# Adaptive-norm FFN on one core: the ternary weight's build on VectorE alone, its loads swapped, and one output tile behind the last block's third passes

## The chip, the cores and the metric

One core of a Trainium2 chip. The metric is the device time of one execution in microseconds; below it stands beside the profiled execution's own time and its span (first to last instruction).

## The reference

Everything is float32. `x` is 16 batches of 256 tokens by 512; `cond` is 16 by 256; the weights are `W3` (256 by 512), `W2` (512 by 512), `weight` and `rram` (512 by 512 each).

```python
q_emb = relu(q @ W3 + b3)                       # q is cond_1024
v_sum = sum(v, axis=1, keepdims=True)           # v is x, n = 256 tokens
h = relu(((n * v + v_sum) * q_emb[:, None, :]) @ W2 + b2)
x_q = where(h > 0.33, 0.5, where(h < -0.33, -0.5, 0.0))
w_q = where(weight > 0.2, 0.6, where(weight < -0.2, -0.6, 0.0))
out = x + einsum('bsd,od->bso', x_q, w_q + rram)
```

Since `h` is not negative, `x_q` is 0.5 where `h` is above 0.33 and 0 elsewhere.

## The kernel before

The 16 batches are taken two at a time, as 8 blocks of 512 tokens. A block's first product is `hid_ps[m]` (four PSUM banks, 128 hidden columns by 512 tokens each), its second is `out_ps[c]` (four banks, 128 tokens by 512 outputs each). Every engine runs a program written out by hand in fixed order, and semaphores tie them together; what is written first on an engine runs first, and a waiting instruction holds everything behind it.

- **VectorE (DVE)** turns the tokens into columns (`transpose_batch`), sums some batches, masks off the lower bits (`cut(n)` for batch n, `cut_w2`), forms the third part (`differ`), compares the first product with the threshold (`hidden(b, m)`) and adds the second product to `x` (`finish(b, c)`). In between it builds the second product's weight: the ternary part plus `rram`, in halves of 128 x 1024 elements (`add_ternary(h)`), then `transpose_weight(h)` and, after ScalarE's rounding (`upper_weight`), `lower_weight(h)`.
- **GpSimd (POOL)** forms the lower parts: `w2_lo` (line 278), then four multiplications of `rram` by 1/0.6 (line 283), then `x_lo` of batches 4 and 5 (`split`, line 293), then `w2_df` (line 301), then `x_lo` of the other batches.
- **ScalarE (ACT)** scales the tokens (`scale`), rounds the upper parts (`upper`), rescales the two-pass sums in PSUM (`turn`) and thresholds the first two blocks (`threshold`).
- **TensorE (PE)** computes blocks 0 and 1 directly from `xT` and `w2_sb` (lines 674 to 686). From block 2 on the first product is three passes of 16 matmuls: `upper_pass` (line 635, needs `x_hi`), `lower_pass` (line 641, needs `x_lo`), and `third_pass` (line 649, needs `x_df` and `turn`). `project(b, c, ...)` (line 666) is the second product of tile c of block b, 8 matmuls; it needs the hidden values of block b and the weight (`wT_lo`, `wT_hi`). In each block's turn TensorE does upper, lower, then the four `project` of the block before, then the third passes. In block 2's turn it has two blocks to project: block 0 (in two halves of columns, `COLS[0]` and `COLS[1]`, the first of which needs only `lower_weight(0)`) and block 1.
- **SyncE (SP)** issues the loads and stores; `rram` goes out ahead of `weight` (lines 239 to 242), and the loads of `x` for the residual of blocks 1 and 2 wait until the weight's staging tiles are free.

At the end, block 7's four third passes are followed by the projections of block 7, which wait for `hidden(7, 3)`.

Of the kernel before, what the change touches and what calls it, by code (L numbers as in the profile page):

```python
# [5 lines left out]
def adaln_ffn_kernel(  # L6
# [11 lines left out]


# [9 lines left out]
    ALU = mybir.AluOpType  # L29
# [6 lines left out]
    BLK = 32  # L36
    QUADS = P // BLK
# [38 lines left out]
    with ctx:  # L76
# [39 lines left out]
        def blocks_view(tiles):  # L116
            return x_res[:, tiles].rearrange("p i d -> p (i d)").rearrange("p (n f) -> p n f", f=FQ)

        w_in = blocks_view(slice(0, TILES))
        r_in = blocks_view(slice(TILES, 2 * TILES))  # L120
        w2_cut = x_cut[:].rearrange("p h k n -> p (h k n)").rearrange("p (k m c) -> p k m c", k=KD, m=KD)
# [63 lines left out]
        s_r_over = sem("rram_over_weight_scale")  # L185
        s_upper = sem("weight_above_added")
        s_ternary = sem("weight_below_less_sum")
# [17 lines left out]
        def _(sp):  # L205
# [33 lines left out]
            for q in range(QUADS):  # L239
                sp.dma_start(r_in[q * BLK:(q + 1) * BLK], rram_split[q]).then_inc(s_r, DMA)  # L240
            for q in range(QUADS):
                sp.dma_start(w_in[q * BLK:(q + 1) * BLK], weight_split[q]).then_inc(s_w, DMA)
# [5 lines left out]
            sp.wait_ge(s_ternary, 2)  # L248
# [22 lines left out]
        def _(pool):  # L271
# [8 lines left out]

            pool.wait_ge(s_r, QUADS * DMA)
            for r in range(0, OB, OB // 4):
                nc.gpsimd.tensor_scalar(r_in[:, r:r + OB // 4], r_in[:, r:r + OB // 4], 1.0 / SC_W, None, ALU.mult  # L283
                                        ).then_inc(s_r_over, 1)
# [130 lines left out]
        def _(dve):  # L415
# [94 lines left out]
            def finish(b, c):  # L510
                tile = x_res[:, res_tile(b, c)]
                dve.wait_ge(s_x_res[b], DMA)
                dve.wait_ge(s_out_ps, TILES * b + c + 1)
                nc.vector.scalar_tensor_tensor(tile, out_ps[c][:], -SC_X * SC_W, tile, ALU.mult, ALU.add).then_inc(s_out, 1)  # L514

            def add_ternary(h):
                rows = slice(h * OB // 2, (h + 1) * OB // 2)
                dve.wait_ge(s_w, QUADS * DMA)
                dve.wait_ge(s_r_over, 2 * (h + 1))
                nc.vector.scalar_tensor_tensor(r_in[:, rows], w_in[:, rows], TH_W, r_in[:, rows],  # L520
                                               ALU.is_gt, ALU.add).then_inc(s_upper, 1)
                dve.wait_ge(s_upper, h + 1)
                nc.vector.scalar_tensor_tensor(r_in[:, rows], w_in[:, rows], -TH_W, r_in[:, rows],
                                               ALU.is_lt, ALU.subtract).then_inc(s_ternary, 1)

            def transpose_weight(h):
                rows = slice(h * OB // 2, (h + 1) * OB // 2)
                dve.wait_ge(s_ternary, h + 1)
                nc.vector.transpose(wT[:, :, COLS[h]].rearrange("p j (n t) -> p n j t", t=BLK),
                                    r_in[:, rows].rearrange("p n (r j) -> p n j r", r=BLK)).then_inc(s_wT, 1)  # L530
# [30 lines left out]
            add_ternary(0)  # L561
            cut(5)
            add_ternary(1)
# [20 lines left out]
            for b in range(DIRECT + 1, BLOCKS):  # L584
# [15 lines left out]
                finish(b - 1, 3)  # L600
                for m in range(KD - 1):
                    hidden(b, m)
            hidden(BLOCKS - 1, 3)
            last = BLOCKS - 1
            for c in range(TILES - 1):
                finish(last, c)
            for h, cols in enumerate(COLS):
# [3 lines left out]
                                               -SC_X * SC_W, tile, ALU.mult, ALU.add).then_inc(s_out, 1)  # L611

        @block.tensor
        def _(pe):
# [77 lines left out]
            for b in range(DIRECT, BLOCKS):  # L692
# [9 lines left out]
                for c in range(TILES):  # L702
                    project(b - 1, c, out_ps[c], every).then_inc(s_out_ps, 1)
                for m in range(KD):
                    third_pass(b, m)
            last = BLOCKS - 1
# [28 lines left out]
```

## Time and profile before

| | us |
|---|---|
| runs of the kernel, median (lowest to highest of 3) | 172.37 (172.34 to 173.12) |
| the profiled execution, its own time | 171.52 |
| its span | 169.7 |
| busy: PE / DVE / ACT / POOL | 161.6 / 119.9 / 96.5 / 59.7 |

The span's share of busy time is 95% on TensorE, 71% on VectorE, 57% on ScalarE and 35% on GpSimd, and TensorE's granted clock is 1.00 of full speed throughout. The chain of waits gives 71% of the span to PE, 12% to POOL and 10% to DVE. These are averages over stages; the rows further down are read stage by stage.

### The profile page before, as it was taken

What the parts mean: (1) busy time and instruction counts of PE and PEld (TensorE: products, weight loads), DVE (VectorE), ACT (ScalarE), POOL (GpSimd) and SP (SyncE); (2) the same over time, 40 slices, a digit from 0 to 9 for tenths busy, and PEclk for the clock granted to TensorE, in tenths of its full rate; (3) what the DMA queues carried; (4) which work ended last, traced back from release to release, by engine and by line L of the source; (5) the groups of instructions that cost most, each with busy time, mean ns of one, the idle gap of its engine ahead of it and who ended that gap; (6) DMA issues with size and microseconds to landing.
All of it is one profiled execution on the core that took longest, in us unless ns stands there. A gap on an engine that the chain in (4) does not pass through costs nothing.

```text
span 169.7 us, 2209 instructions
## 1 busy us (share of the span) xinstructions
PE 161.6 (95%) x704; PEld 133.8 (79%) x704; DVE 119.9 (71%) x151; ACT 96.5 (57%) x220; POOL 59.7 (35%) x74
## 2 busy tenths in 40 slices
PE   7989999997599999999999999999999999999793
PEld 2888997775489888888888888888888888888583
DVE  3589989899977899974699358944891567035432
ACT  2154699959938996398906983398619700500000
POOL 3000029999994097061504260155106230000000
DMA  5999999999970659704990199205800391014023
GB/s 169 240 251 241 256 214 218 227 226 237 320 256 0 244 167 291 291 0 130 252 363 2 65 234 370 77 4 157 337 2 0 134 298 66 0 62 167 23 111 137
DMA packets 31340, 29.01 MB, mean 171 GB/s; under 512 B 1728, under 2 KB 22496, under 8 KB 31328
## 3 DMA queue, kind: packets, MB, share of 16 engines
q1 hardware_dynamic: 30256, 28.07, 60.9%
q10 hardware_dynamic: 1008, 0.79, 1.5%
q8 instruction: 6, 0.10, 0.3%
q14 instruction: 6, 0.05, 0.1%
q0 software_dynamic: 64, 0.00, 0.0%
HBM read 20.47 MB, written 8.39 MB: 170 GB/s over the span
## 4 chain that ended last, share of the span: by engine, by line
PE 71%; POOL 12%; DVE 10%; issue 1%; DVEq 0%
PE out_ps L666 34%; PE hid_ps L641 13%; PE hid_ps L649 13%; PE hid_ps L635 11%; POOL x_lo L293 5%; POOL w_lo L278 4%; POOL x_res L283 4%; DVE xT L424 3%; DVE x_sum L439 2%; DVE x_cut L464 1%; DVE coef L441 1%; DVE x_sum L477 1%; DVE xT L454 1%; PE hid_ps L666 1%; DVE q_emb L435 0%
## 5 line engine op out<-in xcount | busy, mean ns | idle before, releaser
L293 POOL TENSOR_TENSOR x_lo<-xT,x_cut 128x256 fp32r<-128x256 f32 x48 | 38.0, 826 | 54.7 <-DVE x_cut L491 54.7
L666 PE MATMUL out_ps<-wT_lo,hid 128*128 128x512 f32 (+1 forms) x144 | 50.8, 363 | 0.9 <-issue 0.9
L666 PE MATMUL out_ps<-wT_hi,hid 128*128 128x512 f32 (+1 forms) x144 | 50.7, 363 | 0.0
L514 DVE SCALAR_TENSOR_TENSOR x_res<-out_ps,x_res 128x512 f32<-128x512 f32 x31 | 21.3, 689 | 35.3 <-PE out_ps L666 35.3
L321 ACT ACTIVATE xT<-xT,coef,q_scale 128x256 f32<-128x256 f32 x64 | 33.5, 594 | 6.1 <-DVE coef L441 5.9
L666 PEld LDWEIGHTS out_ps<-wT_lo,hid 128*128 128x128 f32 x144 | 27.2, 189 | 5.5 <-issue 1.3
L424 DVE STREAM_TRANSPOSE xT<-x_in 128x1024 f32<-128x1024 f32 x15 | 30.5, 2041 | 0.7 <-PE hid_ps L679 0.7
L666 PEld LDWEIGHTS out_ps<-wT_hi,hid 128*128 128x128 f32 x144 | 27.2, 189 | 4.3
L349 ACT ACTIVATE hid_ps<-hid_ps 128x512 f32<-128x512 f32 x24 | 13.4, 571 | 28.9 <-PE hid_ps L641 28.9
L328 ACT ACTIVATE junk<-xT,q_emb 128x256 bf16<-128x256 f32 x44 | 21.8, 496 | 6.2 <-DVE xT L424 6.2
L641 PE MATMUL hid_ps<-x_lo,w_lo 128*128 128x512 f32 x96 | 22.9, 390 | 1.7 <-POOL x_lo L293 1.7
L635 PE MATMUL hid_ps<-x_hi,w_hi 128*128 128x512 f32 x96 | 22.9, 390 | 0.9 <-ACT x_hi L345 0.9
L649 PE MATMUL hid_ps<-x_df,w_df 128*128 128x512 f32 x96 | 22.7, 389 | 0.0
L641 PEld LDWEIGHTS hid_ps<-x_lo,w_lo 128*128 128x128 f32 x96 | 17.9, 188 | 5.8 <-POOL x_lo L293 2.1
L635 PEld LDWEIGHTS hid_ps<-x_hi,w_hi 128*128 128x128 f32 x96 | 17.9, 188 | 5.3 <-ACT x_hi L345 1.6
L649 PEld LDWEIGHTS hid_ps<-x_df,w_df 128*128 128x128 f32 x96 | 18.0, 188 | 3.7
L507 DVE TENSOR_SCALAR hid<-hid_ps,th_col 128x512 fp32r<-128x512 f32 x24 | 17.8, 748 | 3.1 <-PE hid_ps L649 2.3
L345 ACT CAST x_hi<-x_cut 128x1024 fp32r<-128x1024 f32 x12 | 12.5, 1044 | 5.6 <-DVE x_cut L491 5.6
L500 DVE SCALAR_TENSOR_TENSOR x_df<-x_lo,x_cut 128x1024 fp32r<-128x1024 f32 x12 | 14.6, 1220 | 0.0
L278 POOL TENSOR_TENSOR w_lo<-w_sb,x_cut 128x256 fp32r<-128x256 f32 x8 | 6.7, 887 | 22.0 <-DVE x_cut L464 22.0
L686 PE MATMUL out_ps<-xT,w_sb 128*128 128x512 f32 x32 | 13.9, 593 | 0.0
L686 PEld LDWEIGHTS out_ps<-xT,w_sb 128*128 128x128 f32 x32 | 9.8, 310 | 3.6
(51 smaller groups left out, 129.2 us busy)
## 6 DMA issues: line engine op xcount, KB each, us to landing
x_res<-in_x SPq DMA_DIRECT2D x8, 1024.0 KB, 6.7
out<-x_res SPq DMA_DIRECT2D x31, 256.0 KB, 2.2
x_in<-in_x SPq DMA_DIRECT2D x20, 256.0 KB, 5.0
x_in<-in_x SPq DMA_DIRECT2D x20, 128.0 KB, 5.1
w_sb<-in_L_cond_W SPq DMA_DIRECT2D x5, 256.0 KB, 5.9
x_res<-in_L_ffn_rram_variation SPq DMA_DIRECT2D x4, 256.0 KB, 5.8
x_res<-in_L_ffn_weight SPq DMA_DIRECT2D x4, 256.0 KB, 6.8
w_sb<-in_L_cond_W ACTq DMA_DIRECT2D x1, 256.0 KB, 2.8
```

The costliest lines, as they stand in the source:

```text
L293: nc.gpsimd.tensor_tensor(x_lo[:, s, k, cols], xT[:, s, k, cols], x_cut[:, n % 2, k], ALU.subtract).then_inc(s_x_lo, 1)
L321: nc.scalar.activation(part, part, ACT.Identity, bias=coef[:, n, k:k + 1], scale=q_scale[:, n, k:k + 1]).then_inc(s_xs, 1)
L328: nc.scalar.activation(junk[:, k], xT[:, s, k, cols], ACT.Identity, scale=q_emb[:, n, k:k + 1], accum_out=coef[:, n, k:k + 1]).then_inc(s_ ...
L424: nc.vector.transpose(xT[:, s, :, cols].rearrange("p j (n t) -> p n j t", t=BLK), x_in[:, p % SLOTS, b * NB:(b + 1) * NB].rearrange("p n ( ...
L500: nc.vector.scalar_tensor_tensor(x_df[:, s, :, cols], x_lo[:, s, :, cols].bitcast(F32), -A, x_cut[:, n % 2], ALU.mult, ALU.add).then_inc(s ...
L507: nc.vector.tensor_scalar(hid[:, b % 2, m], hid_ps[m][:], th_col[:, m:m + 1], None, ALU.is_lt).then_inc(s_hid, 1)
L514: nc.vector.scalar_tensor_tensor(tile, out_ps[c][:], -SC_X * SC_W, tile, ALU.mult, ALU.add).then_inc(s_out, 1)
L635: nc.tensor.matmul(hid_ps[m][:], w2_hi[:, k, m], x_hi[:, b % 2, k], start=(k == 0), stop=False)
L641: mm = nc.tensor.matmul(hid_ps[m][:], w2_lo[:, k, m], x_lo[:, b % 2, k], start=False, stop=(k == KD - 1))
L649: mm = nc.tensor.matmul(hid_ps[m][:], w2_df[:, k, m], x_df[:, b % 2, k], start=False, stop=(k == KD - 1), skip_group_check=True)
L666: mm = nc.tensor.matmul(bank[:, cols], hid[:, b % 2, k, c * P:(c + 1) * P], w[:, k, cols], start=(k == 0 and w is wT_lo), stop=(k == KD - ...
L686: mm = nc.tensor.matmul(out_ps[m][:], chunk_columns(w2_sb[:, k], m), xT[:, 1, k], start=(k == 0), stop=(k == KD - 1))
```

## The change

The weight is no longer divided by 0.6 ahead of its sum. Each half of it is built on VectorE by three operations: a compare (`w < -0.2`, written to `wT`, which is not in use yet), a compare and subtraction (`(w > 0.2) - below`, in place), and a multiply and add (`0.6 * ternary + rram`). The four GpSimd multiplications are gone; `rram` is needed one operation later, and `weight` is loaded ahead of it. `cut(5)` stands between the second and the third operation of the first half. Both transposes of the weight now wait for both halves, because the compare's result lies in `wT`. The factor in `finish` becomes 0.5 instead of -0.3.

At the end, the projection of block 6's last tile, `project(6, 3)`, moves behind block 7's third passes, and `finish(6, 3)` behind `hidden(7, 3)`.

```diff
@@ SP
             for q in range(QUADS):
+                sp.dma_start(w_in[q * BLK:(q + 1) * BLK], weight_split[q]).then_inc(s_w, DMA)
+            for q in range(QUADS):
                 sp.dma_start(r_in[q * BLK:(q + 1) * BLK], rram_split[q]).then_inc(s_r, DMA)
-            for q in range(QUADS):
-                sp.dma_start(w_in[q * BLK:(q + 1) * BLK], weight_split[q]).then_inc(s_w, DMA)
...
-            sp.wait_ge(s_ternary, 2)
+            sp.wait_ge(s_wsum, 2)
             load_res(1)
@@ POOL
-            pool.wait_ge(s_r, QUADS * DMA)
-            for r in range(0, OB, OB // 4):
-                nc.gpsimd.tensor_scalar(r_in[:, r:r + OB // 4], r_in[:, r:r + OB // 4], 1.0 / SC_W, None, ALU.mult
-                                        ).then_inc(s_r_over, 1)
@@ DVE
+        w_below = wT[:].rearrange("p j n -> p (j n)").rearrange("p (n f) -> p n f", f=FQ)
-            def add_ternary(h):
+            def compare_weight(h):
                 rows = slice(h * OB // 2, (h + 1) * OB // 2)
                 dve.wait_ge(s_w, QUADS * DMA)
-                dve.wait_ge(s_r_over, 2 * (h + 1))
-                nc.vector.scalar_tensor_tensor(r_in[:, rows], w_in[:, rows], TH_W, r_in[:, rows],
-                                               ALU.is_gt, ALU.add).then_inc(s_upper, 1)
-                dve.wait_ge(s_upper, h + 1)
-                nc.vector.scalar_tensor_tensor(r_in[:, rows], w_in[:, rows], -TH_W, r_in[:, rows],
-                                               ALU.is_lt, ALU.subtract).then_inc(s_ternary, 1)
+                nc.vector.tensor_scalar(w_below[:, rows], w_in[:, rows], -TH_W, None, ALU.is_lt).then_inc(s_below, 1)
+                dve.wait_ge(s_below, h + 1)
+                nc.vector.scalar_tensor_tensor(w_in[:, rows], w_in[:, rows], TH_W, w_below[:, rows],
+                                               ALU.is_gt, ALU.subtract).then_inc(s_ternary, 1)
+
+            def sum_weight(h):
+                rows = slice(h * OB // 2, (h + 1) * OB // 2)
+                dve.wait_ge(s_r, QUADS * DMA)
+                dve.wait_ge(s_ternary, h + 1)
+                nc.vector.scalar_tensor_tensor(r_in[:, rows], w_in[:, rows], SC_W, r_in[:, rows],
+                                               ALU.mult, ALU.add).then_inc(s_wsum, 1)
 
             def transpose_weight(h):
-                dve.wait_ge(s_ternary, h + 1)
+                dve.wait_ge(s_wsum, 2)
...
             cut(4)
-            add_ternary(0)
+            compare_weight(0)
             cut(5)
-            add_ternary(1)
+            sum_weight(0)
+            compare_weight(1)
+            sum_weight(1)
             transpose_weight(0)
             transpose_weight(1)
...
                 finish(b - 1, 2)
-                finish(b - 1, 3)
+                if b < BLOCKS - 1:
+                    finish(b - 1, 3)
                 for m in range(KD - 1):
                     hidden(b, m)
             hidden(BLOCKS - 1, 3)
+            finish(BLOCKS - 2, 3)
@@ PE
-                for c in range(TILES):
+                for c in range(TILES - 1):
                     project(b - 1, c, out_ps[c], every).then_inc(s_out_ps, 1)
+                if b < BLOCKS - 1:
+                    project(b - 1, TILES - 1, out_ps[TILES - 1], every).then_inc(s_out_ps, 1)
                 for m in range(KD):
                     third_pass(b, m)
+            project(BLOCKS - 2, TILES - 1, out_ps[TILES - 1], every).then_inc(s_out_ps, 1)
```

VectorE where the weight is built, before (`x_res` holds both staging tiles, `weight` and `rram`; L491 is `cut`, L520 and L523 are `add_ternary`, L529 and L535 are the weight's transposes and `lower_weight`):

```order
46 L491 TENSOR_SCALAR x_cut<-xT 128x1024
47 L520 SCALAR_TENSOR_TENSOR x_res<-x_res 128x1024
48 L523 SCALAR_TENSOR_TENSOR x_res<-x_res 128x1024
49 L491 TENSOR_SCALAR x_cut<-xT 128x1024
50 L520 SCALAR_TENSOR_TENSOR x_res<-x_res 128x1024
51 L523 SCALAR_TENSOR_TENSOR x_res<-x_res 128x1024
52 L529 STREAM_TRANSPOSE wT<-x_res 128x8x4x32 x2
53 L535 TENSOR_TENSOR wT_lo<-wT,wT_hi 128x4x256 x2
```

The same place on VectorE now (L485 is `cut`, L513 and L515 are `compare_weight`, L522 is `sum_weight`):

```order
46 L485 TENSOR_SCALAR x_cut<-xT 128x1024
47 L513 TENSOR_SCALAR wT<-x_res 128x1024
48 L515 SCALAR_TENSOR_TENSOR x_res<-x_res,wT 128x1024
49 L485 TENSOR_SCALAR x_cut<-xT 128x1024
50 L522 SCALAR_TENSOR_TENSOR x_res<-x_res 128x1024
51 L513 TENSOR_SCALAR wT<-x_res 128x1024
52 L515 SCALAR_TENSOR_TENSOR x_res<-x_res,wT 128x1024
53 L522 SCALAR_TENSOR_TENSOR x_res<-x_res 128x1024
54 L528 STREAM_TRANSPOSE wT<-x_res 128x8x4x32 x2
55 L534 TENSOR_TENSOR wT_lo<-wT,wT_hi 128x4x256 x2
```

Two operations more stand between `cut(4)` and the transposes; four two-input operations stay four.

GpSimd's program from the lower parts of `W2` to those of the last batches, before:

```order
9 L278 TENSOR_TENSOR w_lo<-w_sb,x_cut 128x256 x8
10 L283 TENSOR_SCALAR x_res<-x_res 128x512 x4
11 L293 TENSOR_TENSOR x_lo<-xT,x_cut 128x256 x8
12 L301 TENSOR_TENSOR w_df<-w_hi,w_lo 128x256 x8
13 L293 TENSOR_TENSOR x_lo<-xT,x_cut 128x256 x40
```

The same place on GpSimd now:

```order
9 L277 TENSOR_TENSOR w_lo<-w_sb,x_cut 128x256 x8
10 L287 TENSOR_TENSOR x_lo<-xT,x_cut 128x256 x8
11 L295 TENSOR_TENSOR w_df<-w_hi,w_lo 128x256 x8
12 L287 TENSOR_TENSOR x_lo<-xT,x_cut 128x256 x40
```

The four multiplications between `w2_lo` and the first `x_lo` are gone; nothing else moves there.

TensorE in the last block's turn now, from the end of `project(6, 2)` to the start of `project(6, 3)` (L669 is `project`, L652 the third passes, each row with its PSUM bank):

```order
369 L669 MATMUL out_ps2<-wT_hi,hid 128x512
370 L652 MATMUL hid_ps0<-x_df,w2_df 128x512 x4
371 L652 MATMUL hid_ps1<-x_df,w2_df 128x512 x4
372 L652 MATMUL hid_ps2<-x_df,w2_df 128x512 x4
373 L652 MATMUL hid_ps3<-x_df,w2_df 128x512 x4
374 L669 MATMUL out_ps3<-wT_lo,hid 128x512
```

Before, the eight matmuls into `out_ps3` stood ahead of the first third pass, and block 7's own projection into `out_ps0` followed the last one directly.

## Rows read from the trace of the kernel before

**Rows 1.** Chain that ended last, pieces in order: start us, us, what.

```profile
...
31.15 6.05 POOL x_res L283 x4
37.19 8.07 POOL x_lo L293 x8
...
45.31 3.92 PE hid_ps L641 x16
49.23 14.95 PE out_ps L666 x96
...
154.85 3.63 PE hid_ps L649 x16
158.48 0.89 issue
159.37 6.68 PE out_ps L666 x32
```

**Rows 2.** Timeline of VectorE, 32 to 50 us: start us, us, engine, line, operation.

```profile
...
32.02 0.16 DVE L479 TENSOR_TENSOR coef<-x_sum,q_emb 128x4 f32<-128x4 f32 x1
32.54 1.19 DVE L491 TENSOR_SCALAR x_cut<-xT 128x1024 int32<-128x1024 int32 x1 [0.36 <-issue]
34.30 1.54 DVE L520 SCALAR_TENSOR_TENSOR x_res<-x_res 128x1024 f32<-128x1024 f32 x1 [0.57 <-POOL x_res L283]
35.88 1.52 DVE L523 SCALAR_TENSOR_TENSOR x_res<-x_res 128x1024 f32<-128x1024 f32 x1
37.31 1.21 DVE L491 TENSOR_SCALAR x_cut<-xT 128x1024 int32<-128x1024 int32 x1
38.45 1.74 DVE L520 SCALAR_TENSOR_TENSOR x_res<-x_res 128x1024 f32<-128x1024 f32 x1
40.23 1.65 DVE L523 SCALAR_TENSOR_TENSOR x_res<-x_res 128x1024 f32<-128x1024 f32 x1
41.80 3.99 DVE L529 STREAM_TRANSPOSE wT<-x_res 128x1024 f32<-128x1024 f32 x2
45.70 1.33 DVE L535 TENSOR_TENSOR wT_lo<-wT,wT_hi 128x1024 fp32r<-128x1024 f32 x1
```

**Rows 3.** Timeline of ScalarE, 33 to 48 us.

```profile
...
33.24 2.08 ACT L321 ACTIVATE xT<-xT,coef,q_scale 128x256 f32<-128x256 f32 x4
...
47.02 1.04 ACT L378 CAST wT_hi<-wT 128x1024 fp32r<-128x1024 f32 x1
```

**Rows 4.** Timeline of all engines, 0 to 40 us: a TensorE row.

```profile
...
24.82 13.91 PE L686 MATMUL out_ps<-xT,w_sb 128*128 128x512 f32 x32
```

**Rows 5.** Timeline of TensorE, 44.8 to 49.3 us.

```profile
...
49.07 0.28 PE L666 MATMUL out_ps<-wT_lo,hid 128*128 128x256 f32 x1
```

**Rows 6.** Costliest groups: counts | busy us, mean ns | idle before, releaser.

```profile
...
L500 DVE SCALAR_TENSOR_TENSOR x_df<-x_lo,x_cut 128x1024 fp32r<-128x1024 f32 x12 | 14.6, 1220 | 0.0
```

**Rows 7.** Groups by line and form of GpSimd, 70 to 130 us.

```profile
...
L293 POOL TENSOR_TENSOR x_lo<-xT,x_cut 128x256 fp32r<-128x256 f32 x28 | 19.9, 746 | 43.9 <-DVE x_cut L491 43.9
```

**Rows 8.** Line 242, the weight's four loads: duration, first and last start, landing.

```profile
...
L242 SPq DMA_DIRECT2D x_res<-in_L_ffn_weight x4: 1105/1152/1609, 21.4 to 25.4; - x4
...
DMA to landing us min/median/max: 6.8/6.8/7.5
```

**Rows 9.** Timeline of VectorE, 58 to 67 us.

```profile
...
62.09 0.68 DVE L491 TENSOR_SCALAR x_cut<-xT 128x1024 int32<-128x1024 int32 x1
...
65.80 1.39 DVE L507 TENSOR_SCALAR hid<-hid_ps,th_col 128x512 fp32r<-128x512 f32 x2
```

**Rows 10.** Timeline of ScalarE, 58 to 100 us.

```profile
...
59.02 2.07 ACT L321 ACTIVATE xT<-xT,coef,q_scale 128x256 f32<-128x256 f32 x4
```

**Rows 11.** Timeline of all engines, 157.6 to 159.7 us.

```profile
...
157.41 1.07 PE L649 MATMUL hid_ps<-x_df,w_df 128*128 128x512 f32 x4
...
158.51 0.75 DVE L507 TENSOR_SCALAR hid<-hid_ps,th_col 128x512 fp32r<-128x512 f32 x1 [0.16 <-PE hid_ps L649]
...
159.67 0.39 PE L666 MATMUL out_ps<-wT_hi,hid 128*128 128x512 f32 x1
```

More of the change, by code:

```diff
@@ L184, in adaln_ffn_kernel @@
         s_out = sem("out_tile_ready")
-        s_r_over = sem("rram_over_weight_scale")
-        s_upper = sem("weight_above_added")
-        s_ternary = sem("weight_below_less_sum")
+        s_below = sem("weight_below_compared")
+        s_ternary = sem("weight_ternary_ready")
+        s_wsum = sem("weight_summed")
         s_wT = sem("weight_transposed")
@@ L513, in finish @@
                 dve.wait_ge(s_out_ps, TILES * b + c + 1)
-                nc.vector.scalar_tensor_tensor(tile, out_ps[c][:], -SC_X * SC_W, tile, ALU.mult, ALU.add).then_inc(s_out, 1)
-            def add_ternary(h):
+                nc.vector.scalar_tensor_tensor(tile, out_ps[c][:], SC_X, tile, ALU.mult, ALU.add).then_inc(s_out, 1)
+            def compare_weight(h):
                 rows = slice(h * OB // 2, (h + 1) * OB // 2)
                 dve.wait_ge(s_w, QUADS * DMA)
-                dve.wait_ge(s_r_over, 2 * (h + 1))
-                nc.vector.scalar_tensor_tensor(r_in[:, rows], w_in[:, rows], TH_W, r_in[:, rows],
-                                               ALU.is_gt, ALU.add).then_inc(s_upper, 1)
-                dve.wait_ge(s_upper, h + 1)
-                nc.vector.scalar_tensor_tensor(r_in[:, rows], w_in[:, rows], -TH_W, r_in[:, rows],
-                                               ALU.is_lt, ALU.subtract).then_inc(s_ternary, 1)
+                nc.vector.tensor_scalar(w_below[:, rows], w_in[:, rows], -TH_W, None, ALU.is_lt).then_inc(s_below, 1)
[8 more added lines that the diff above has]
+                                               ALU.mult, ALU.add).then_inc(s_wsum, 1)
             def transpose_weight(h):
                 rows = slice(h * OB // 2, (h + 1) * OB // 2)
-                dve.wait_ge(s_ternary, h + 1)
+                dve.wait_ge(s_wsum, 2)
                 nc.vector.transpose(wT[:, :, COLS[h]].rearrange("p j (n t) -> p n j t", t=BLK),
@@ L610, in _ @@
                 nc.vector.scalar_tensor_tensor(tile, out_ps[TILES - 1][:, cols] if h == 0 else hid_ps[0][:, cols],
-                                               -SC_X * SC_W, tile, ALU.mult, ALU.add).then_inc(s_out, 1)
+                                               SC_X, tile, ALU.mult, ALU.add).then_inc(s_out, 1)
         @block.tensor
```

## The prediction

> **What bounds the kernel now.** I read the chain of waits first, then the timelines of the stretch in which the chain is not TensorE's. In the chain [rows 1] the reader is to see two halves. Up to 45.31 us it runs through GpSimd: four multiplications of `rram` (6.05 us), then the eight `x_lo` pieces of batches 4 and 5 (8.07), which release TensorE's first lower passes. From 45.31 to the end every piece is a TensorE piece that adjoins the one before, but for one gap of 0.89 us at 158.48, ahead of block 7's own projections. So only two things pay: an earlier start of that unbroken row, and closing the gap. A stall put into the row costs in full.
>
> The timeline of VectorE [rows 2] shows the second line that runs beside GpSimd's: `cut(4)` at 32.54, four weight operations of 1.52 to 1.74 us with `cut(5)` among them, transposes at 41.80, `lower_weight(0)` from 45.70 to 47.03. TensorE's first `project` follows at 49.07 [rows 5], when the lower passes are through; the weight had been ready 2.0 us. That 2.0 us is the most by which VectorE's line may slip unseen today, and it disappears once the lower passes come sooner.
>
> **The change, part by part.**
>
> *GpSimd without its multiplications.* Taken alone this frees 6.05 us of the chain. How much arrives at TensorE is set by what is next. TensorE's direct products of block 1 run without a break to 38.73 (24.82 + 13.91, [rows 4]). Upper and lower passes are 16 matmuls each at 3.63 us a group [rows 1], so the lower passes cannot end before about 38.7 + 7.25 = 45.95, against 48.95 now (45.31 + 3.63). The most that the head can give is 3.0 to 3.1 us. `x_lo` must be ready by 42.3: GpSimd starts after `cut(4)` and its eight pieces take 8.07 at the disturbed pace, so about 33.4 to 41.5. That is in time. The rounding of `x_hi` for batch 5 follows `cut(5)` and is done near 37.6 (36.57 + 1.04, the duration of such a rounding, [rows 3]), in time for 38.7 too.
>
> *VectorE's line.* I put the new order at the measured durations. A row's successor starts some 0.08 us before the row ends where it waits for nothing, and 0.04 after it where it waits for the result (35.88 behind 34.30 + 1.54, [rows 2]). Today `cut(4)` starts 0.36 us late with GpSimd's multiplication under way; with GpSimd idle it starts at 32.10 and takes 0.68, as batch 7's does alone [rows 9]. First compare: VectorE is at it (32.72) before GpSimd gets its first `x_lo` piece, so 0.69, to 33.41. No row shows this compare; the nearest is `cut`, the same engine operation at the same 128 x 1024 float32, from 0.68 alone to 1.21 beside GpSimd (`cut(5)`, [rows 2]). The dearest it could be is the 1.54 of a two-input operation. Second compare 33.45, at 1.70 to 35.15. I take 1.70 for all four two-input operations, since GpSimd runs `x_lo` pieces beside them as it does beside the 1.74 and 1.65 of [rows 2]; alone such an operation takes 1.22 [rows 6]. `cut(5)` needs batch 5 scaled, which ScalarE ends at 35.32 [rows 3] as today; so 35.36 to 36.57. First sum 36.50 to 38.20; compare 38.12 to 39.33 at the disturbed 1.21; subtraction 39.37 to 41.07; second sum 41.11 to 42.81; transposes at 42.85. That is 1.05 later than 41.80. `lower_weight(0)` then ends at 48.08, and TensorE's first `project` starts at about 48.1. Against 49.07 that gains 0.95, less some 0.05 because it now starts out of a wait: **0.9**. The lower passes end at 45.95, so a new wait of about 2.1 us for `wT_lo` stands there: VectorE's line has taken GpSimd's place.
>
> Bounds of this term: with all four two-input operations at 1.22 and compare and cut at 0.68, the line is faster than TensorE's floor and the gain is 3.1. With the compares at 1.54 and the rest at 1.74, the transposes slip by another 1.1 and the gain is about -0.2.
>
> The Trainium skill, page "SBUF — State Buffer", section "Who interferes with whom", says that a VectorE instruction with two SBUF inputs and a GpSimd instruction that reads SBUF exclude each other, and that the later one waits for the whole of the earlier one. The 1.74 and 1.65 of [rows 2], against 1.22 alone, show a delay of about 0.45, less than the 0.746 of a whole GpSimd piece [rows 7]; by the rule at its full price the sum would be the third rival's.
>
> *Weight ahead of `rram` in SP's queue.* The first compare needs `weight` at 32.7, now four places earlier. `rram` takes the place that `weight` had: issued by 25.4, landed by 25.4 + 7.5 = 32.9 [rows 8], needed at 36.5. Nothing, with 3.6 us of cover.
>
> *Both transposes wait for both halves.* VectorE is in order and the first transpose already stood behind the second half; only the 0.12 for a wait on the last result, counted above. SP's load of block 1's residual tiles moves with it by 1 us; the tiles are used only behind all of block 0's projections.
>
> *What slips behind VectorE's line.* Behind `lower_weight(1)` stand the transposes of batches 6 and 7, then ScalarE's work on them. `lower_weight(1)` waits for ScalarE's rounding, 48.06 today [rows 3] and 1.05 later, so it ends near 50.5; its user, the second column half, starts at 48.1 + 3.84 (32 matmuls, each 0.12) = 51.9: covered by 1.4. (64 such matmuls and 32 at 0.227 make the 14.95 of [rows 1].) ScalarE's scaling of batch 7 ends at 61.09 [rows 10], then 62.14, so `cut(7)` starts at 62.18 instead of 62.09 [rows 9]. Through `finish`, the transpose of batch 8 and `finish(1, 3)` it carries `hidden(2, 0)` from 66.55 (half of the 1.39 behind 65.80, and the usual overlap) to 66.64. Block 3's first upper pass wants it at 67.81 today (64.18 + 3.63: the end of the 14.95 of [rows 1], then third passes) and at 66.9 then. Covered by 0.25, the thinnest place of the forecast.
>
> *The last block.* `project(6, 3)`, eight matmuls or 1.8 us, now stands between the third passes and `project(7, 0)`. `hidden(7, 3)` ends at 158.51 + 0.75, 0.78 after the last third pass [rows 11], so it is hidden. The gap in the row of matmuls is more than 0.89 when start is set against start: the four at 157.41 step by 0.227, the next but one was due at 158.55 and stands at 159.67 [rows 11]. That gives **1.1**, with 0.9 as its low bound. The moved `finish(6, 3)` falls before `finish(7, 0)` and its store some 5 us ahead of the last: nothing.
>
> *Sum*: 0.9 + 1.1 = 2.0. The profiled execution took 171.52 (span 169.7), so 169.5 (span 167.7). The runs' median of 172.37 lies 0.85 above it; the same step from there gives 170.4, which is what I forecast for the median.
>
> **The rivals.** What a measurement of this kernel can tell from no change is about 0.5%, 0.86 us.
>
> 1. *Faster still (20%)*: without the multiplications VectorE is less disturbed than I take it. For it: `differ` averages 1.22 over twelve. Against: GpSimd is busy through the whole stretch in both kernels. At 1.3 to 1.4 a two-input operation the line is 1.2 to 1.8 shorter, so the head gives 2.1 to 2.7 and the time is 168.6 to 169.2.
> 2. *The weight's wait is thin at block 3 (7%)*: the 0.25 us cover of `hidden(2, 0)` fails by some tenths and block 3 starts late by them; 170.7 to 171.1.
> 3. *Full exclusion (12%)*: each two-input operation waits for a whole GpSimd piece, 1.22 + 0.746 = 1.97, and the second compare and `cut(5)` take 0.68 + 0.746. Three of the four count in full (the first has the wait for ScalarE to hide in), so 3 x 0.27 + 2 x 0.22 = 1.25 more, and the head gives -0.3. Only the last block's 1.1 is left, less 0.3: 171.5, about no change.
> 4. *The last block gives nothing (3%)*: the gap is marked as issue, not as a wait for VectorE, so it might belong to the start of the projections itself. Against: it ends 0.1 after `hidden(7, 3)`. Then 171.5.
> 5. *Slower (4%)*: `rram`, now behind `weight`, lands late and the first sum waits, with the transposes behind it. It decides from a landing at 36.5 + 2.0 = 38.5 on, 5.6 after the last of today's in that place [rows 8]; by 0.5% slower it is at 39.4, and at 41 the time is 174.9.
>
> **How the numbers follow.** The forecast's own case (the head gives 0.4 to 1.6, the last block 0.9 to 1.1) has 54% and 169.7 to 171.1. All cases with 8 in 10 between them reach from rival 1 to rival 3, and the bounds of the head term (-0.2 to 3.1) with them: 168.7 to 171.6. Faster by over 0.5% are the forecast, rivals 1 and 2 and a little of 3 and 4, 82%; within 0.5% most of 3 and 4, 14%; slower 4%.
>
> **What would show it.** In the changed profile: the chain's early GpSimd part shorter, with VectorE's weight operations in it; TensorE's lower passes from about 42.3 with hardly a wait; a TensorE wait of 1 to 3 us for `wT_lo` that ends near 48.1; three weight operations a half at 0.7 to 1.2, 1.7 and 1.7; no gap above 0.1 us after block 7's third passes; no TensorE wait at block 3. I am wrong if the compares cost as much as two-input operations, if the four two-input operations are far from 1.7 on either side, or if TensorE waits again between 48 and the end.

## The result: 1.0 us faster, half of the forecast

| | before | changed |
|---|---|---|
| median of 14 executions each, us | 172.19 | 171.21 |
| lowest, highest | 171.56, 173.12 | 170.11, 174.31 |
| profiled execution: own time, span | 171.52, 169.7 | 170.11, 168.3 |

The ratio is 0.9937 with a 95% interval of 0.9912 to 0.9962: a gain of 1.0 us, 0.6%, inside the stated range, where 2.0 was forecast. Medians here are over all executions; ratios and intervals leave disturbed ones out. The profiled execution of the kernel before is not one of the 14; that of the changed kernel is, and it is also the fastest of them. From profile to profile the span fell by 1.4 us. The difference between the 1.4 and the 1.0 is the subject of the first experiments.

What the profile after shows. The page's busy times of the changed kernel, as share of the span and number of instructions:

```profile
...
PE 161.3 (96%) x704; PEld 133.8 (79%) x704; DVE 121.1 (72%) x153; ACT 96.4 (57%) x220; POOL 55.8 (33%) x70
```

The chain of waits of the changed kernel, start, duration and what; it no longer goes through GpSimd's multiplications but through VectorE's weight operations, and then, unlike [rows 1], through block 2's work up to block 3:

```profile
...
41.42 1.59 DVE x_res L522
...
43.03 2.03 DVE wT L528
...
62.25 0.04 DVE x_cut L485
...
66.47 0.67 DVE hid L501
...
67.28 3.92 PE hid_ps L638 x16
...
152.79 3.63 PE hid_ps L652 x16
156.42 8.21 PE out_ps L669 x40
```

From the third passes at 152.79 to the projections at 156.42 the pieces adjoin: the gap of [rows 1] is gone. But TensorE's row, unbroken from 45.31 us in [rows 1], now starts anew at 67.28, out of a wait.

VectorE's timeline of the changed kernel, which answers to [rows 2] (L485 `cut`, L513 and L515 the compares, L522 the sum):

```profile
...
32.71 0.69 DVE L485 TENSOR_SCALAR x_cut<-xT 128x1024 int32<-128x1024 int32 x1 [0.36 <-issue]
33.32 0.69 DVE L513 TENSOR_SCALAR wT<-x_res 128x1024 f32<-128x1024 f32 x1
34.04 1.63 DVE L515 SCALAR_TENSOR_TENSOR x_res<-x_res,wT 128x1024 f32<-128x1024 f32 x1
35.62 1.19 DVE L485 TENSOR_SCALAR x_cut<-xT 128x1024 int32<-128x1024 int32 x1
36.74 1.75 DVE L522 SCALAR_TENSOR_TENSOR x_res<-x_res 128x1024 f32<-128x1024 f32 x1
38.41 1.22 DVE L513 TENSOR_SCALAR wT<-x_res 128x1024 f32<-128x1024 f32 x1
39.66 1.65 DVE L515 SCALAR_TENSOR_TENSOR x_res<-x_res,wT 128x1024 f32<-128x1024 f32 x1
41.42 1.58 DVE L522 SCALAR_TENSOR_TENSOR x_res<-x_res 128x1024 f32<-128x1024 f32 x1
43.03 3.96 DVE L528 STREAM_TRANSPOSE wT<-x_res 128x1024 f32<-128x1024 f32 x2
46.91 1.24 DVE L534 TENSOR_TENSOR wT_lo<-wT,wT_hi 128x1024 fp32r<-128x1024 f32 x1
```

The compare takes 0.69 alone and 1.22 beside GpSimd, the two-input operations 1.58 to 1.75, the transposes start at 43.03 against 42.85 forecast. Only the first row disagrees: `cut(4)` still starts 0.36 us late, now with GpSimd idle, and stands at 32.71 where 32.10 was forecast.

GpSimd's timeline of the changed kernel at the same place:

```profile
...
33.48 10.78 POOL L287 TENSOR_TENSOR x_lo<-xT,x_cut 128x256 fp32r<-128x256 f32 x8 [2.12 <-DVE x_cut L485]
```

The eight `x_lo` pieces take 10.78 us, not the 8.07 of [rows 1]. Piece by piece the reason shows. GpSimd in the kernel before, two pieces beside `cut(5)`, two beside two-input operations, and one of the last four, beside the transposes:

```profile
...
37.16 1.94 POOL L293 TENSOR_TENSOR x_lo<-xT,x_cut 128x256 fp32r<-128x256 f32 x2
...
39.07 3.40 POOL L293 TENSOR_TENSOR x_lo<-xT,x_cut 128x256 fp32r<-128x256 f32 x2
...
43.14 0.73 POOL L293 TENSOR_TENSOR x_lo<-xT,x_cut 128x256 fp32r<-128x256 f32 x1
```

GpSimd in the changed kernel, single pieces beside a two-input operation, beside a compare, and beside a transpose:

```profile
...
37.36 1.72 POOL L287 TENSOR_TENSOR x_lo<-xT,x_cut 128x256 fp32r<-128x256 f32 x1
...
39.04 1.18 POOL L287 TENSOR_TENSOR x_lo<-xT,x_cut 128x256 fp32r<-128x256 f32 x1
...
43.54 0.72 POOL L287 TENSOR_TENSOR x_lo<-xT,x_cut 128x256 fp32r<-128x256 f32 x1
```

A piece takes 0.73 us beside a transpose, about 1.15 beside a `cut` or a compare, and 1.72 beside a two-input operation. Before, two of the eight met a two-input operation and four met only transposes; now four meet a two-input operation and one a transpose.

TensorE's timeline, which answers to [rows 5]:

```profile
...
44.32 3.92 PE L644 MATMUL hid_ps<-x_lo,w_lo 128*128 128x512 f32 x16 [1.71 <-POOL x_lo L287]
48.21 0.39 PE L669 MATMUL out_ps<-wT_lo,hid 128*128 128x256 f32 x1
```

All engines of the changed kernel around the first projection, the weight load's row:

```profile
...
48.21 0.19 PEld L669 LDWEIGHTS out_ps<-wT_lo,hid 128*128 128x128 f32 x1 [0.39 <-DVE wT_lo L534]
```

TensorE's lower passes wait 1.71 us for `x_lo` and start at 44.32, and the first projection follows at 48.21 (forecast 48.1, before 49.07). It is held by `wT_lo` too (46.91 + 1.24 = 48.15), but only by a few tenths: both lines arrive together.

### The profile page after: what moved, and what is told of

It reads as the page before. It is cut to its first block, busy times and chain, and to the rows that moved or that the text cites. A ratio compares the mean times of both kernels' runs of the same rounds, so it can differ in the third digit from the quotient of the medians.

```text
span 168.3 us, 2207 instructions
## 1 busy us (share of the span) xinstructions
PE 161.3 (96%) x704; PEld 133.8 (79%) x704; DVE 121.1 (72%) x153; ACT 96.4 (57%) x220; POOL 55.8 (33%) x70
## 4 chain that ended last, share of the span: by engine, by line
PE 58%; ACT 17%; DVE 15%; issue 4%; DVEq 0%
PE out_ps L669 25%; PE hid_ps L638 11%; PE hid_ps L644 11%; PE hid_ps L652 11%; ACT xT L315 7%; DVE xT L418 5%; ACT junk L322 4%; ACT hid L364 2%; DVE x_res L522 2%; DVE x_sum L433 2%; ACT hid L367 2%; ACT w_hi L357 1%; DVE wT L528 1%; DVE x_res L515 1%; ACT hid_ps L343 1%
## 5 line engine op out<-in xcount | busy, mean ns | idle before, releaser
L287 POOL TENSOR_TENSOR x_lo<-xT,x_cut 128x256 fp32r<-128x256 f32 x48 | 40.1, 869 | 58.1 <-DVE x_cut L485 50.4
L669 PE MATMUL out_ps<-wT_lo,hid 128*128 128x512 f32 (+1 forms) x144 | 50.8, 363 | 0.0
L669 PE MATMUL out_ps<-wT_hi,hid 128*128 128x512 f32 (+1 forms) x144 | 50.7, 362 | 0.0
L669 PEld LDWEIGHTS out_ps<-wT_lo,hid 128*128 128x128 f32 x144 | 27.2, 189 | 4.6 <-DVE wT_lo L534 0.4
L669 PEld LDWEIGHTS out_ps<-wT_hi,hid 128*128 128x128 f32 x144 | 27.2, 189 | 4.2
L652 PE MATMUL hid_ps<-x_df,w_df 128*128 128x512 f32 x96 | 22.7, 389 | 0.0
L652 PEld LDWEIGHTS hid_ps<-x_df,w_df 128*128 128x128 f32 x96 | 18.0, 188 | 3.7
```

The lines of the kernel that those rows point to most:

```text
L287: nc.gpsimd.tensor_tensor(x_lo[:, s, k, cols], xT[:, s, k, cols], x_cut[:, n % 2, k], ALU.subtract).then_inc(s_x_lo, 1)
L652: mm = nc.tensor.matmul(hid_ps[m][:], w2_df[:, k, m], x_df[:, b % 2, k], start=False, stop=(k == KD - 1), skip_group_check=True)
L669: mm = nc.tensor.matmul(bank[:, cols], hid[:, b % 2, k, c * P:(c + 1) * P], w[:, k, cols], start=(k == 0 and w is wT_lo), stop=(k == KD - ...
```

## The experiments

The granted clock was recorded for nearly every execution. It separates the executions of one kernel, so here it stands for all kernels that ran ("full" is a mean granted clock of 0.995 or more; spans in us; for the kernel before, all executions run beside the experiments):

| kernel | executions | below 0.995 | median span at full clock | median span below |
|---|---|---|---|---|
| before | 61 | 16 | 170.1 | 170.65 |
| changed (first runs and repeat) | 26 | 14 | 168.5 | 170.05 |
| new head only | 12 | 8 | 169.75 | 171.9 |
| new last block only | 12 | 2 | 168.8 | 169.85 |
| changed, `cut(5)` late | 11 | 2 | 169.1 | 170.65 |
| before, `cut(5)` early | 6 | 6 | - | 173.3 |
| changed, `cut(5)` late, `finish(1, 2)` first | 6 | 1 | 168.0 | 169.3 |
| changed, `rram` first | 12 | 5 | 169.3 | 170.9 |
| changed, sum without `rram` | 4 | 0 | 167.3 | - |
| changed, `finish(1, 2)` first | 6 | 4 | 168.8 | 171.65 |

**The changed kernel again** (no edit).

> The changed kernel once more. In its first profile the span fell by 1.4 us (169.7 to 168.3), while the medians fell by 1.0 and its executions fell into two groups: mean granted clock 1.00 with spans of 168.2 to 168.9, and 0.988 to 0.990 with 169.2 to 170.4. Theory A: the change itself brings the lower clock into some executions, by where TensorE stands idle; then both groups come again here, and the kernel before shows none below 0.995. Rival B: the lower clock comes with the chip or the hour; then the kernel before shows it as often. Ratio expected 0.990 to 0.996 under both.

Measured: 171.41 us, ratio 0.9939 (0.9906 to 0.9972). 6 of 12 executions had a clock of 0.99 or less. Half of Theory A held: both groups came again. The other half was wrong as written, since the kernel before has such executions too, 8 of the 34 then beside it. The profiled execution was one of the six, and shows where it happens. TensorE's timeline of this run, the lower passes:

```profile
...
46.84 5.44 PE L644 MATMUL hid_ps<-x_lo,w_lo 128*128 128x512 f32 x16 [2.43 <-POOL x_lo L287]
```

Its windows (length; busy us and instructions of PE, PEld, DVE, ACT, POOL; then the granted clock, DMA share and GB/s):

```profile
...
44.00:46.00 2.00, 0.41 (x2) 0.00 (x0) 1.97 (x2) 0.70 (x2) 2.00 (x2) 1.00 0.11 44
46.00:48.00 2.00, 1.16 (x3) 0.97 (x4) 2.00 (x2) 0.41 (x1) 2.00 (x4) 0.67 0.55 116
48.00:50.00 2.00, 2.00 (x7) 1.52 (x6) 2.00 (x2) 2.00 (x4) 2.00 (x4) 0.50 0.98 379
50.00:52.00 2.00, 2.00 (x10) 1.66 (x9) 0.83 (x2) 1.78 (x3) 2.00 (x3) 0.98 0.57 197
```

TensorE stood idle 2.43 us for `x_lo`. Then the granted clock is at its lower level (0.50, that is 1.2 GHz instead of 2.4) from within the 46 to 48 window to about 50, and the 16 lower passes take 5.44 us instead of 3.92: 1.5 us lost.

VectorE's timeline of the same run shows a second source of spread, the row of a 128 x 4 operation that took 0.16 and 0.17 us in the first two profiles (before and changed):

```profile
...
28.78 2.66 DVE L473 TENSOR_TENSOR coef<-x_sum,q_emb 128x4 f32<-128x4 f32 x1
```

It put VectorE's whole line 2.5 us later (`cut(4)` at 35.23), with nothing in the program to account for it. In the traces of the other eight experiments the same row takes 0.46 to 0.88 us, so the first two profiles are the short ones, and what stands ahead of `cut(4)` in them is not typical.

**The new head only.** The last block's edit undone:

```diff
-                for c in range(TILES - 1):
+                for c in range(TILES):
                     project(b - 1, c, out_ps[c], every).then_inc(s_out_ps, 1)
-                if b < BLOCKS - 1:
-                    project(b - 1, TILES - 1, out_ps[TILES - 1], every).then_inc(s_out_ps, 1)
...
-            project(BLOCKS - 2, TILES - 1, out_ps[TILES - 1], every).then_inc(s_out_ps, 1)
...
-                if b < BLOCKS - 1:
-                    finish(b - 1, 3)
+                finish(b - 1, 3)
...
-            finish(BLOCKS - 2, 3)
```

> The changed kernel with the last block in the order of before: only the weight's part of the change. Both profiles together say that the first projection moves from 49.07 to 48.2 and that 0.3 is given back at block 3, so this should gain 0.5 to 0.7 us (ratio 0.996 to 0.997), and its trace should again have the gap of 0.9 us after the last third pass. Rival (full exclusion between VectorE and GpSimd): no gain. If the lower clock comes from the head, its executions show it here as well and the ratio is 0.998 to 1.003.

Measured: 172.79 us, ratio 1.0005 (0.9969 to 1.0042). The weight's part gains nothing in the ratio (its median is 0.7 above the kernel before), and 8 of 12 executions were below full clock, the highest share so far. The forecast gain of 0.5 to 0.7 did not come; the ratio is where the expectation put it if the lower clock comes from the head. TensorE's windows of its profiled execution show a fall that lies ahead of the head's, too:

```profile
...
10.00:20.00 10.00, 10.00 (x38) 9.27 (x38) 9.48 (x24) 5.06 (x12) 0.00 (x0) 0.84 1.12 247
...
44.00:50.00 6.00, 3.95 (x12) 3.14 (x13) 5.84 (x4) 3.20 (x6) 6.00 (x7) 0.77 0.60 185
```

The 0.84 between 10 and 20 us stands where the change has touched nothing, and TensorE had been idle just 0.24 and 0.58 us there; no trace shows what brings that fall. So a count of executions below full clock is an upper bound of what the head does; the 0.77 of 44 to 50 is the head's. The last block's wait is back in TensorE's timeline:

```profile
...
161.72 0.47 PE L667 MATMUL out_ps<-wT_lo,hid 128*128 128x512 f32 x1 [0.89 <-issue]
```

**The new last block only.** The same edit made in the kernel before, with its head as it was.

> The kernel before with the last block in the new order: only that part of the change. Theory: 1.1 us less, 0.9 at least (ratio 0.9935 to 0.995), since TensorE's gap of 0.9 us and the slower first matmul behind it are filled. Rival: the gap belongs to the start of the projections and returns elsewhere; ratio 0.999 to 1.001. If the lower clock comes from the head of the changed kernel, all executions here stand at 0.995 or above.

Measured: 171.25 us, ratio 0.9939 (0.991 to 0.9968). The theory held, and that is all of the change's measured gain; at full clock the median span falls from 170.1 to 168.8, 1.3 us. The two profiles, laid on each other at the first projection (49.07 and 49.48 us, spans of 169.7 and 169.0), give 1.1. 10 of 12 executions were at full clock. The last statement of the expectation, that all would be, missed by two.

**`cut(5)` late.** In the changed kernel:

```diff
-            cut(5)
             sum_weight(0)
+            cut(5)
             compare_weight(1)
```

> The changed kernel with batch 5's mask (cut(5)) behind the first half's sum, where it stood relative to the weight's work before. cut(5) ends 1.7 us later, near 38.4, so x_hi of batch 5 is ready near 39.6 and the first upper pass waits 0.6 to 0.9 us; but GpSimd is still at batch 4's pieces at 38.4 and the lower passes wait for x_lo until 44.3 in any case. Theory: no difference from the changed kernel (within 0.3 us). Rival: the order matters because GpSimd goes idle without the mask; then the lower passes start up to 1 us later and the time is up to 1 us longer than the changed kernel's.

Measured: 171.49 us, ratio 0.9915 (0.9877 to 0.9952), beside the repeat's 171.41 and 0.9939; the intervals overlap. The theory of no difference held. 9 of 11 executions were at full clock, but with a median span of 169.1 against the changed kernel's 168.5: the late mask kept the clock up, and by itself made nothing measurably faster. TensorE's timeline here, upper and lower passes:

```profile
...
39.45 3.92 PE L638 MATMUL hid_ps<-x_hi,w_hi 128*128 128x512 f32 x16 [0.97 <-ACT x_hi L339]
44.16 3.92 PE L644 MATMUL hid_ps<-x_lo,w_lo 128*128 128x512 f32 x16 [0.79 <-POOL x_lo L287]
```

`x_lo` comes at the same time (44.16 against 44.32), so GpSimd did not go idle for want of the mask, and the rival is out. What the late mask does is to split TensorE's wait into two, 0.97 and 0.79 us, instead of one of 1.7 to 2.4.

**`cut(5)` early in the kernel before.** The mirror image, to test that reading:

```diff
             cut(4)
-            add_ternary(0)
             cut(5)
+            add_ternary(0)
             add_ternary(1)
```

> The kernel before with one thing moved: batch 5's mask, cut(5), ahead of the first half's weight operations instead of behind them. So far executions with a mean granted clock of 0.99 or less are 22 of 38 in the kernels with the new head, and 12 of 57 in the kernel before, the last-block-only kernel and the one with cut(5) late. Theory A: the clock falls because TensorE's upper passes come early and it then stands idle longer for x_lo (1.7 us before, 2.4 in two traces with the fall, 0.8 with cut(5) late). Here x_hi is ready by 37.9, the upper passes end near 42.5 and x_lo near 45.3, so the idle time grows to 2.7 us: most executions (8 of 12 or more) at 0.99 or less, and the median 0.5 to 1.5 us slower than before. Rival B: the clock falls for another reason in the new head (the loads' order, the three operations); then this kernel shows it no oftener than before and takes the same time within 0.3 us.

Measured: 175.22 us, ratio 1.0138 (1.0089 to 1.0187), 2.9 us slower by the medians, and all 6 executions at 0.99 or less. Theory A held in sign and mechanism; the size was twice the top of its range. TensorE's timeline:

```profile
...
46.41 6.06 PE L641 MATMUL hid_ps<-x_lo,w_lo 128*128 128x512 f32 x16 [4.30 <-POOL x_lo L293]
```

The windows of the same run:

```profile
...
44.00:46.00 2.00, 0.00 (x0) 0.00 (x0) 2.00 (x2) 1.05 (x2) 2.00 (x4) 0.55 0.93 170
46.00:48.00 2.00, 1.59 (x4) 1.31 (x5) 2.00 (x2) 2.00 (x4) 2.00 (x3) 0.50 0.97 370
48.00:50.00 2.00, 2.00 (x7) 1.52 (x6) 0.97 (x2) 1.13 (x2) 2.00 (x3) 0.50 0.87 223
50.00:52.00 2.00, 2.00 (x8) 1.65 (x7) 2.00 (x2) 0.00 (x0) 2.00 (x3) 0.74 0.76 295
```

The idle time is 4.30 us, more than the 2.7 expected: `x_hi` comes earlier and the lower passes start 1.1 us later than before. The clock falls while TensorE is still idle, and the lower passes take 6.06 us, 2.1 too many. One edit of the change, taken alone, costs 1.4%; in the trace these are 1.1 us of later start and 2.1 of slow passes, so not all of it is the clock.

**`cut(5)` late and `finish(1, 2)` first.** Both edits in the changed kernel:

```diff
             finish(1, 1)
-            cut(7)
             finish(1, 2)
+            cut(7)
             transpose_batch(8)
```

> The changed kernel with cut(5) behind the first sum, and with finish(1, 2) ahead of cut(7) in block 2. In the changed profile cut(7) waits 0.85 us for ScalarE and then takes 1.10 beside GpSimd, and hidden(2, 0) behind it lets TensorE wait 0.23 us at block 3. Theory: finish(1, 2) fills that wait, hidden(2, 0) comes 0.5 us sooner and the wait at block 3 is gone: 0.25 to 0.3 us less than with cut(5) late alone, spans of 167.9 to 168.3 at full clock, ratio to before about 0.989 to 0.991. Rival: the wait at block 3 has another cause (the transpose of batch 8 waits for something else) and stays.

Measured: 170.17 us, ratio 0.9862 (0.9817 to 0.9906) in 6 executions, 2.2 us below the 172.34 beside it and a little under the expected ratio. It is the fastest version that computes the whole output, and faster than the kernel before. Against the changed kernel it is likely faster but not shown to be: its interval ends where the repeat's begins (0.9906), and it has 6 executions. VectorE's timeline in block 2:

```profile
...
61.88 0.69 DVE L508 SCALAR_TENSOR_TENSOR x_res<-out_ps,x_res 128x512 f32<-128x512 f32 x1 [0.32 <-PE out_ps L669]
62.49 1.02 DVE L485 TENSOR_SCALAR x_cut<-xT 128x1024 int32<-128x1024 int32 x1
...
65.95 2.74 DVE L501 TENSOR_SCALAR hid<-hid_ps,th_col 128x512 fp32r<-128x512 f32 x4
```

`hidden(2, 0)` starts at 65.95 against 66.39 in the changed kernel, and TensorE's wait at block 3 is gone. Its trace and that of the last block alone, with `cut(4)` at 32.87 and 32.90 us, can be compared directly: spans of 168.0 and 169.0. So the head is worth 1.0 us where neither the clock nor block 3 takes it back.

**`rram` first.** The two loops of loads in SP's queue put back in the order of before, nothing else.

> The changed kernel with rram loaded ahead of the weight again. The first compare needs the weight at 33.3 and it landed by 32.9 in the profile before. Theory: at most 0.3 us of wait on VectorE ahead of the compare; the time within 0.3 us of the changed kernel's 171.2 to 171.4. Rival: the order of the loads is what keeps the compare on time, and VectorE waits 0.5 us or more, so that wT_lo, and the first projection with it, comes as much later.

Measured: 172.15 us, ratio 0.9947 (0.9904 to 0.999), against the changed kernel's 0.9937 and 0.9939. No wait stands ahead of the first compare in its trace. The median is 0.7 to 0.9 above the changed kernel's, so the expectation missed; what makes the difference stays open. The ratio and the trace give no cause to lay it on the order of the loads. Its profiled execution is of use otherwise. TensorE's timeline:

```profile
...
45.33 3.92 PE L644 MATMUL hid_ps<-x_lo,w_lo 128*128 128x512 f32 x16 [2.38 <-POOL x_lo L287]
```

Here TensorE was idle 2.38 us too, and the clock stayed at 1.00 and the passes at 3.92 us. An idle time of that length brings the lower clock in some executions and not in others.

**The sum without `rram`.** In the changed kernel the sum leaves out the addition of `rram`, so it has one input:

```diff
-                nc.vector.scalar_tensor_tensor(r_in[:, rows], w_in[:, rows], SC_W, r_in[:, rows],
-                                               ALU.mult, ALU.add).then_inc(s_wsum, 1)
+                nc.vector.tensor_scalar(r_in[:, rows], w_in[:, rows], SC_W, None, ALU.mult).then_inc(s_wsum, 1)
```

> The changed kernel with rram left out of the weight's sum: the third operation of each half is a multiplication with one input instead of a multiply-add with two. Same shape, same place. Theory (two-input operations and GpSimd's two-input pieces slow each other): the two sums fall from 1.75 and 1.58 to 0.7 to 1.2 us, and GpSimd's eight x_lo pieces, 10.8 us together in the changed kernel, fall below 10; x_lo and wT_lo then both come 1 us or more sooner, and the first projection moves from 48.2 to 46.5 to 47.5. If only wT_lo comes sooner and x_lo stays at 44.3, the first projection stays within 0.2 us of 48.1, which shows that x_lo alone binds. Rival: GpSimd's pieces are slow for another reason than VectorE and stay at 10.8.

Measured: 169.21 us, ratio 0.981 (0.9756 to 0.9863) in 4 executions, all at full clock. VectorE's timeline:

```profile
...
33.68 0.69 DVE L485 TENSOR_SCALAR x_cut<-xT 128x1024 int32<-128x1024 int32 x1 [0.36 <-issue]
...
37.71 1.22 DVE L522 TENSOR_SCALAR x_res<-x_res 128x1024 f32<-128x1024 f32 x1
...
41.85 1.04 DVE L522 TENSOR_SCALAR x_res<-x_res 128x1024 f32<-128x1024 f32 x1
```

GpSimd's timeline of the same run:

```profile
...
34.45 9.71 POOL L287 TENSOR_TENSOR x_lo<-xT,x_cut 128x256 fp32r<-128x256 f32 x8 [2.95 <-DVE x_cut L485]
```

The sums take 1.22 and 1.04, and the eight pieces 9.71 us instead of 10.78. `cut(4)` happened to start 0.97 us later in this execution than in the changed kernel's profile, so the two are set against each other from there: the first projection comes 48.1 - 33.7 = 14.4 us behind `cut(4)`, against 48.2 - 32.7 = 15.5. Read without this, the rows would mislead: lower passes at 44.2 and first projection at 48.1 stand where they stood in the changed kernel's profile, as if nothing but `wT_lo` had moved, but both lines come 1.1 us sooner behind `cut(4)`. VectorE's two-input operations do slow GpSimd's: 10.78 - 9.71 is the two pieces that now take 1.18 us instead of 1.72. 1.1 us of the head hangs on two of the four.

**`finish(1, 2)` first, alone.** The same swap in the changed kernel, `cut(5)` left early.

> The changed kernel with finish(1, 2) ahead of cut(7) and cut(5) left early. With cut(5) late as well, the spans were 167.8 to 168.5 in 5 of 6 executions. Theory: two separate costs. The wait of 0.23 us at block 3 is gone here too, so executions at full clock have spans of 167.8 to 168.3; but TensorE's wait for x_lo is as long as in the changed kernel, so about half of the executions or more still have a granted clock of 0.99 or less and spans of 169 and above, and the median stays 0.5 us or more above the version with both. Rival: the swap alone makes the gain and the clock does not matter; then the median is within 0.3 us of 170.2.

Measured: 172.96 us in 6 executions, beside 172.82 for the kernel before; there is no ratio. 4 of 6 were below full clock, as expected. The two at full clock had spans of 167.6 and 170.0. TensorE's timeline:

```profile
...
45.02 5.49 PE L644 MATMUL hid_ps<-x_lo,w_lo 128*128 128x512 f32 x16 [2.45 <-POOL x_lo L287]
```

2.45 us of idle time, and again a lower pass of 5.49 us. The wait at block 3 is absent here, but that says nothing of the swap: it is absent as well in the traces of the repeat and of the head only, which have no swap but a fallen clock. There the slow passes bring TensorE to block 3 some 1.5 us later behind VectorE's line, and `hidden(2, 0)` is ready. So the two costs do not add up: a fall of the clock hides the wait at block 3. What the swap is worth shows only at full clock, in the trace of `cut(5)` late and `finish(1, 2)` first, and in one execution of 167.6 here.

## Why the prediction missed half of the gain

**Range and direction held, the size did not.** 2.0 us were forecast, and 1.0 measured. 171.21 lies above the forecast's own case (169.7 to 171.1) and above rival 2's 170.7 to 171.1, though rival 2's mechanism is what came. By its steps:

- *The last block, 1.1*: right. Alone it measured 1.1 between the profiles, 1.3 at full clock and a ratio of 0.9939.
- *VectorE's line*: right to 0.2 us (transposes 43.03 for 42.85), but the 0.2 is what two misses leave: `cut(4)` started 0.61 later than forecast, and from it to the transposes the line took 10.32 instead of 10.75, since three of the four two-input operations took 1.58 to 1.65 and not 1.70. I laid the 0.36 us ahead of `cut(4)` on GpSimd's multiplication; it stands unchanged without it, so it is not that. The compare's price, bounded from 0.68 to 1.54, was the 0.69 and 1.22 that I took.
- *GpSimd's line*: this is the step that failed. "`x_lo` must be ready by 42.3 ... about 33.4 to 41.5. That is in time." I took the pieces at 8.07 for eight, the old disturbed pace, without asking what that pace had been disturbed by. In [rows 2] only three of the operations beside them, `cut(5)` and two with two inputs, contend; beside the transposes from 41.80 on a piece takes 0.73. In the new order all but the last 1.2 us of GpSimd's stretch lies beside contending ones, at 1.72 us a piece where they have two inputs, and the eight took 10.78. So `x_lo` came at 44.3, TensorE's wait stayed in front of the lower passes, and no new wait of 2.1 us for `wT_lo` appeared. The first projection fell on 48.2 all the same, because both lines ended there within 0.2 us. The right number of this term came partly by luck.
- *The thinnest place*: the 0.25 us of cover at block 3 was named, and rival 2 was given 7%. It happened, in all four traces of the new head at full clock without the swap. VectorE's timeline in the changed kernel's block 2:

```profile
...
62.25 1.10 DVE L485 TENSOR_SCALAR x_cut<-xT 128x1024 int32<-128x1024 int32 x1 [0.85 <-ACT xT L315]
...
66.39 2.71 DVE L501 TENSOR_SCALAR hid<-hid_ps,th_col 128x512 fp32r<-128x512 f32 x4
```

  `cut(7)` waits for ScalarE until 62.25, as worked out (62.18). Then it takes 1.10 instead of 0.68 beside GpSimd's pieces for batch 6, and `hidden(2, 0)` brings a wait into TensorE's row. The forecast priced this `cut` at its undisturbed duration. TensorE's third passes of block 2 and upper passes of block 3, in the kernel before and in the changed one:

```profile
...
64.02 3.79 PE L649 MATMUL hid_ps<-x_df,w_df 128*128 128x512 f32 x16
67.65 3.79 PE L635 MATMUL hid_ps<-x_hi,w_hi 128*128 128x512 f32 x16
```

```profile
...
63.25 3.79 PE L652 MATMUL hid_ps<-x_df,w_df 128*128 128x512 f32 x16
67.28 3.92 PE L638 MATMUL hid_ps<-x_hi,w_hi 128*128 128x512 f32 x16 [0.23 <-DVE hid L501]
```

  The wait is marked 0.23, but it costs 0.5. From start to start it is 4.03 us instead of 3.63, and the passes behind it take 0.1 longer, as they start out of a wait. The head's gain is 0.86 at the first projection, 0.77 at 63.25 and 0.25 from block 3's lower passes on (71.28 before, 71.03 now). So block 3 takes back two thirds of the head's gain.
- *The clock*: missing altogether. At full clock the median span fell by 1.6 us (170.1 to 168.5), over all executions by 1.0. The 0.6 between them is an estimate of what the lower clock takes, and a high one, since a late `cut(4)` makes a span longer too and comes with the long idle time. The forecast counted TensorE's idle time before the lower passes as harmless as long as it did not grow the sum. At this place the granted clock was 1.00 after idle times of 0.8 to 1.7 us; after 2.29, 2.43, 2.45 and 4.30 us it fell to 0.50 for some 3 us or more, costing the lower passes 1.5 to 2.1 us.

  The change makes that idle time longer because `cut(5)` releases the upper passes earlier by more than `x_lo` gains. Counted from the start of `cut(4)`, the upper passes can start 5.2 us behind it instead of 7.1, the lower ones 11.6 instead of 12.8. That adds 0.6 to 0.7 us to the idle time of 1.72 in the four traces with an early `cut(5)` and the unchanged sum where `cut(4)` started at 33.4 or later. In the changed kernel's own profile it started at 32.71, block 1's direct products held the upper passes, and the idle time was 1.71, as before. So this fast execution did not show the new cost.

  In the kernels with the new head and an early `cut(5)` (changed with its repeat, head only, `rram` first, swap only) 31 of 56 executions were below full clock; without `rram` in the sum, where the idle time was 1.26 us, none of 4. With the old head (before and last block only) it is 18 of 73, and with the new head and a late `cut(5)` 3 of 17. Moving the mask in the kernel before, alone, turned it to 6 of 6. That this one edit raises the share is shown, and so is, in four traces, the place of the fall. That it acts through the length of the idle time is argued from these traces. Where and why the clock fell in executions of the kernel before was not traced. How long the idle time must be is not shown, since 2.38 us once passed without a fall.

The head, then, gives about 0.3 us at full clock (0.25 between the profiles; 168.5 against 168.8 with the last block alone, and 169.75 against 170.1 without it) and loses it again to the clock in more than half of the executions. That fits 1.0005 by itself, and 0.9937 for the whole, no better than the last block's 0.9939.

The Trainium skill, page "SBUF — State Buffer", section "Who interferes with whom", says of a VectorE instruction with two SBUF inputs and a GpSimd instruction that reads SBUF that one blocks until the other is done. The runs agree in kind: making two of VectorE's operations one-input ones gave GpSimd back 1.1 us. They do not show full exclusion in size. A piece beside a two-input operation grew from 0.73 to 1.72, by 0.99, less than the 1.22 of that operation. From 33.3 to 44.2 VectorE and GpSimd did work that alone takes 4 x 1.22 + 3 x 0.69 = 6.95 us and 8 x 0.746 = 5.97, together 12.9 us, in 10.9. I had used the rule to price VectorE's loss; most of the loss was GpSimd's.

What stays open: what holds `cut(4)` for 0.36 us, in all eleven traces; why an operation of 0.16 us took 0.46 to 2.66 in nine of them; and what the late mask is worth alone. `cut(4)` starts anywhere from 32.5 to 35.2 us in kernels that are the same up to there. Besides that operation, the traces show two reasons: in the trace of the head only, the early fall of the clock made 32 matmuls take 9.31 us instead of 8.29, and with `rram` first TensorE waited 1.3 us for the loads of `w_sb`. These shift spans by a microsecond or two in kernels old and new.

## What to carry to other kernels

Price an operation beside another engine by what that engine will be doing in the new order, not by its old mean; and price the other engine's work again too. When a change releases a TensorE stage earlier than the one that follows it, the idle time between them has to be added up: it can cost a clock step that no sum of durations shows. Read a wait's cost from start to start and not from its mark. And compare executions by granted clock before trusting one profile, as the fastest of them is not typical.

## What the runs showed of the hardware

A 128 x 1024 float32 compare with a constant, in SBUF, took 0.69 us alone and 1.22 beside GpSimd's two-input pieces. GpSimd's 128 x 256 subtraction took 0.73 us beside a VectorE transpose, about 1.15 beside a one-input VectorE operation and 1.72 beside one with two inputs; eight of them went from 8.07 to 10.78 us. After idle times of 2.29 to 4.30 us TensorE's granted clock was in four traces of five at 1.2 instead of 2.4 GHz when it started again or soon after (the fifth had been idle 2.38), and 16 matmuls of 128 x 512 took 5.4 to 6.1 us instead of 3.9.
